# Norms batch by batch in a two-layer transformer block, and GpSimd's paddings and weight splits of the second layer's projections moved

## What was changed

In three norms the second root follows the first batch's modulations and hi copies on ScalarE, and VectorE splits the first batch to lo between the second statistics and the second root's result. VectorE gates six of the eight tiles before the first statistics, and the last two behind them. The router's matmuls go in two halves, each behind its batch's transposes. In the second layer's projections GpSimd fills most of the padding at the start of the block, and ScalarE and GpSimd take the k and v weight chunks one at a time between rotations; there and in the last part TensorE still transposes both batches before the first matmul. The first norm is called as before, except that the last hi copy of its first batch comes before the first modulation of its second.

```diff
@@ -254,15 +254,21 @@
         for t in tiles:
             sync.dma_start(self.g.x[:, t, :], self.x_dram[t * P:(t + 1) * P, :]).then_inc(self.x_in[t], 16)
 
-    def dve_stats(self, dve):
+    def dve_gate(self, dve, t):
+        if t % TT == 0:
+            dve.wait_ge(self.gate.rows_out, t // TT + 1)
+        dve.tensor_tensor(self.xn[:, t, :], self.g.y[:, t, :], self.gate.out[:, 0, t // TT, :], ALU.mult)\
+           .then_inc(self.gated, 1)
+
+    def dve_stats(self, dve, by_batch=False, split=True):
+
+
         g = self.g
         link = Chain(dve, self.chain)
+        ahead = NT - 2 if by_batch else NT
         if self.gate is not None:
-            for t in range(NT):
-                if t % TT == 0:
-                    dve.wait_ge(self.gate.rows_out, t // TT + 1)
-                dve.tensor_tensor(self.xn[:, t, :], g.y[:, t, :], self.gate.out[:, 0, t // TT, :],
-                                  ALU.mult).then_inc(self.gated, 1)
+            for t in range(ahead):
+                self.dve_gate(dve, t)
         for b in range(B):
             tiles = range(b * TT, (b + 1) * TT)
             for t in tiles:
@@ -277,6 +283,11 @@
             link(last)
             h = slice(b * TT, (b + 1) * TT)
             dve.tensor_scalar(self.var[:, h], self.mv[:, h, 1], EPS, None, ALU.add).then_inc(self.var_ready, 1)
+            if self.gate is not None and b == 0:
+                for t in range(ahead, NT):
+                    self.dve_gate(dve, t)
+            if by_batch and split and b == 1:
+                self.dve_split(dve, (0,))
             dve.wait_ge(self.std_ready, b + 1)
             link(dve.reciprocal(self.rstd[:, h], self.std[:, h]))
 
@@ -288,37 +299,43 @@
                 dve.tensor_scalar(self.xn[:, t, :], g.x[:, t, :], self.mv[:, t, 0:1], self.rstd[:, t:t + 1],
                                   ALU.subtract, ALU.mult).then_inc(self.normed, 1)
 
-    def dve_split(self, dve):
+    def dve_split(self, dve, batches=range(B)):
         g = self.g
-        for b in range(B):
+        for b in batches:
             for k in range(KT):
                 dve.wait_ge(self.split_hi, b * KT + k + 1)
                 cols = slice(b * T, (b + 1) * T)
                 dve.tensor_tensor(g.hl[:, k, cols], self.hf[:, k, cols], g.hh[:, k, cols].bitcast(F32),
                                   ALU.subtract).then_inc(self.split_lo, 1)
 
-    def act(self, act):
+    def act_root(self, act, b):
+        h = slice(b * TT, (b + 1) * TT)
+        act.wait_ge(self.var_ready, b + 1)
+        act.activation(self.std[:, h], self.var[:, h], ACT.Sqrt).then_inc(self.std_ready, 1)
+
+    def act(self, act, by_batch=False, split=True):
         g = self.g
-        for b in range(B):
-            h = slice(b * TT, (b + 1) * TT)
-            act.wait_ge(self.var_ready, b + 1)
-            act.activation(self.std[:, h], self.var[:, h], ACT.Sqrt).then_inc(self.std_ready, 1)
+        self.act_root(act, 0)
+        if not by_batch:
+            self.act_root(act, 1)
         if self.mod_ready is not None:
             act.wait_ge(*self.mod_ready)
         for b in range(B):
+            if by_batch and b:
+                self.act_root(act, b)
             for k in range(KT):
                 act.wait_ge(self.turned, b * KT + k + 1)
                 act.activation(self.hf[:, k, b * T:(b + 1) * T], g.bank[k][:, :], ACT.Identity,
                                scale=g.mod[:, self.scale, k * B + b:k * B + b + 1],
                                bias=g.mod[:, self.shift, k * B + b:k * B + b + 1]).then_inc(self.affine, 1)
-
-                if b * KT + k:
+                if split and k:
                     self.act_hi(act, b * KT + k - 1)
-        self.act_hi(act, B * KT - 1)
-
-    def pe(self, pe):
+            if split:
+                self.act_hi(act, b * KT + KT - 1)
+
+    def pe(self, pe, batches=range(B)):
         g = self.g
-        for b in range(B):
+        for b in batches:
             pe.wait_ge(self.normed, (b + 1) * TT)
             for k in range(KT):
                 if b:
@@ -807,9 +824,9 @@
         for dst, src in zip((self.w[:, :, :], self.b[:, :], self.bias[:, :], self.descend[:, :]), self.srcs):
             eng.dma_start(dst, src).then_inc(self.loaded, 16)
 
-    def pe(self, pe):
+    def pe(self, pe, b):
         pe.wait_ge(self.loaded, 64)
-        for t in range(NT):
+        for t in range(b * TT, (b + 1) * TT):
             if t % TT == 0:
                 pe.wait_ge(self.norm.affine, (t // TT + 1) * KT)
             for k in range(KT):
@@ -826,7 +843,7 @@
         link = Chain(dve, self.chain)
         over = lambda x, n: x.unsqueeze(2).to_broadcast([P, NT, n])
         each = lambda x, n: x.unsqueeze(1).to_broadcast([P, NT, n])
-        dve.wait_ge(self.logits, 1)
+        dve.wait_ge(self.logits, B)
         dve.wait_ge(self.loaded, 64)
         link(dve.tensor_tensor(self.e[:, :, :], self.bank[:, 0:NT * E0].rearrange("p (t e) -> p t e", e=E0),
                                each(self.b[:, :], E0), ALU.add))
@@ -1192,26 +1209,41 @@
 
         @block.gpsimd
         def _(pool):
-            norm.pool(pool)
-            chunks.pool(pool, range(2 * KT))
-            pool.wait_ge(chunks.split, 2 * KT)
-            for x, one in ((g.q1, 0.0), (g.k1, 1.0)):
-                rest = x[:, :, :].rearrange("p t (h s) -> p (t h) s", s=PAD)[:, :, HD1:]
-                pool.memset(rest, one).then_inc(s_["padded"], 1)
-            pool.wait_ge(norm.split_lo, B * KT)
-            pool.wait_ge(s_["padded"], 2)
-            pair = lambda x: x.rearrange("p (h i two) -> p h i two", h=H1, two=2)
-            for n, (t, c) in enumerate(rotated):
+            def pad(x, tiles, value):
+                rest = x[:, tiles, :].rearrange("p t (h s) -> p (t h) s", s=PAD)[:, :, HD1:]
+                pool.memset(rest, value).then_inc(s_["padded"], 1)
+
+            def rotate(n):
+                t, c = rotated[n]
                 dst = (g.q1 if c == 0 else g.k1)[:, t, :].rearrange("p (h s) -> p h s", s=PAD)[:, :, 0:HD1]\
                     .rearrange("p h (i two) -> p h i two", two=2)
                 cos, sin = pair(by_cos[:, n % 2, :]), pair(by_sin[:, n % 2, :])
+                m = pieces.index((t, c))
                 pool.wait_ge(s_["cos_done"], n + 1)
-                m = pieces.index((t, c))
-                if m == NT:
-                    chunks.pool(pool, range(2 * KT, 3 * KT))
                 pool.wait_ge(freed[m % 4], m // 4 + 1)
                 pool.tensor_tensor(dst[:, :, :, 0], cos[:, :, :, 0], sin[:, :, :, 1], ALU.subtract).then_inc(s_["even"], 1)
                 pool.tensor_tensor(dst[:, :, :, 1], cos[:, :, :, 1], sin[:, :, :, 0], ALU.add).then_inc(s_["odd"], 1)
+
+            pair = lambda x: x.rearrange("p (h i two) -> p h i two", h=H1, two=2)
+            pad(g.q1, slice(1, NT), 0.0)
+            pad(g.k1, slice(KT, NT), 1.0)
+            norm.pool(pool)
+            chunks.pool(pool, range(KT))
+            pool.wait_ge(norm.gated, NT)
+            pad(g.q1, slice(0, 1), 0.0)
+            pool.wait_ge(norm.split_lo, B * KT)
+            pool.wait_ge(s_["padded"], 3)
+            for n in range(NT):
+                rotate(n)
+                if n < KT:
+                    chunks.pool(pool, (KT + n,))
+            pool.wait_ge(chunks.split, 2 * KT)
+            pad(g.k1, slice(0, KT), 1.0)
+            pool.wait_ge(s_["padded"], 4)
+            for n in range(NT, 2 * NT):
+                rotate(n)
+                if n < NT + KT:
+                    chunks.pool(pool, (KT + KT + n - NT,))
 
         @block.tensor
         def _(pe):
@@ -1231,26 +1263,25 @@
         @block.scalar
         def _(act):
             chunks.act(act, range(KT))
-            norm.act(act)
-            chunks.act(act, range(KT, 2 * KT))
+            norm.act(act, by_batch=True)
             act.wait_ge(s_["trig_in"], 16)
             for n, (t, c) in enumerate(pieces):
                 if c == 2:
                     continue
                 r = rotated.index((t, c))
                 act.wait_ge(s_["mm"], n + 1)
-                if n == NT:
-                    chunks.act(act, range(2 * KT, 3 * KT))
                 if r >= 2:
                     act.wait_ge(s_["odd"], r - 1)
                 act.activation(by_cos[:, r % 2, :], g.bank[4 + n % 4][:, :], ACT.Copy,
                                scale=trig[:, c, 0, t % TT:t % TT + 1]).then_inc(s_["cos_done"], 1)
+                if r % NT < KT:
+                    chunks.act(act, ((1 + r // NT) * KT + r % NT,))
 
         @block.vector
         def _(dve):
             rows.dve(dve)
-            norm.dve_stats(dve)
-            norm.dve_split(dve)
+            norm.dve_stats(dve, by_batch=True)
+            norm.dve_split(dve, (1,))
             dve.wait_ge(norm.split_lo, B * KT)
             dve.wait_ge(s_["trig_in"], 16)
             for n, (t, c) in enumerate(pieces):
@@ -1899,21 +1930,22 @@
             @block.scalar
             def _(act):
                 router.load(act)
```

(11 more changed lines are left out.)

## The program it belongs to

```python
h = _layernorm(x, axis=-1) * (1 + ca) + sa
x = x + ga * _L0_attn_ref(h, ...)
h = _layernorm(x, axis=-1) * (1 + cb) + sb
x = x + gb * _L0_ffn_ref(h, ...)        # router, 16 experts, a shared one
...
h = _layernorm(x, axis=-1) * (1 + ca) + sa
x = x + ga * _L1_attn_ref(h, ...)       # rotary, 32 heads of 16
h = _layernorm(x, axis=-1) * (1 + cb) + sb
x = x + gb * _L1_ffn_ref(h, ...)        # h @ W.T + b, and the adapters
```

## The kernel as it stood

| | |
|---|---|
| median of 3 runs (lowest, highest) | 1748.63 us (1746.11, 1753.48) |
| the profiled execution's own time, its span | 1752.36 us, 1750.7 us |
| busy share: TensorE, VectorE, ScalarE, GpSimd | 86%, 57%, 47%, 31% |
| router norm: router's 64 matmuls | 909.71 to 920.34 us |
| projections: TensorE busy, 1345 to 1365 us | 20.00 of 20.00 us |
| VectorE's three small `n_fix` operations, router norm | 0.16, 0.16, 0.17 us |
| the same before the projections | 0.73, 1.18, 1.19 us |

### Profiler output for the unedited kernel

How to read it: one execution, slowest core, us unless ns; L and a number is a source line. 1 busy time by engine, 2 the same in 40 slices (tenths; PEclk the granted TensorE clock), 3 DMA queues, 4 the chain that set the end, 5 groups by cost and what they waited for, 6 DMA issues and landing times. The chain is left out here.

```text
span 1750.7 us, 24205 instructions
## 1 busy us (share of the span) xinstructions
PE 1513.5 (86%) x8152; PEld 1156.3 (66%) x8152; DVE 1006.1 (57%) x2495; ACT 822.3 (47%) x1812; POOL 536.6 (31%) x469
## 2 busy tenths in 40 slices
PE   6699999999999999998746999999939877776868
PEld 2577788777887788777534888886627533333557
DVE  5466666666666666666464454454482455554354
ACT  2376667666676666666421222222133155555141
POOL 0553424334343424322021132122049011111350
PEclk9799999999999999999956999999959899999779
DMA  5210101101020101000012123122020000000111
GB/s 192 85 49 13 46 10 37 31 13 43 2 54 13 43 13 37 19 1 1 1 50 74 54 68 94 54 66 60 1 72 1 1 1 1 1 1 1 52 45 42
DMA packets 34703, 63.13 MB, mean 36 GB/s; under 512 B 4621, under 2 KB 4621, under 8 KB 34595
## 3 DMA queue, kind: packets, MB, share of 16 engines
q1 hardware_dynamic: 33875, 61.70, 11.5%
q10 hardware_dynamic: 720, 0.06, 0.0%
HBM read 59.64 MB, written 2.11 MB: 35 GB/s over the span
## 5 line engine op out<-in xcount | busy, mean ns | idle before, releaser
L543 POOL TENSOR_TENSOR a_turned<-a_by_cos,a_by_sin 128x512 f32<-128x512 f32 x80 | 103.1, 1289 | 406.3 <-DVE a_by_sin L725 406.3
L683 ACT ACTIVATE a_probs<-a_probs,a_negmax 128x128 f32<-128x128 f32 (+3 forms) x256 | 143.1, 559 | 125.3 <-DVE a_negmax L742 124.1
L1483 DVE CUSTOM_DVE_ANT_0 banks<-banks,shade 128x128 f32<-128x128 f32 (+3 forms) x256 | 117.2, 525 | 90.2 <-PE banks L1363 90.2
L742 DVE CUSTOM_DVE_ANT_0 a_probs<-banks,shade 128x128 f32<-128x128 f32 (+3 forms) x256 | 124.5, 486 | 72.9 <-PE banks L95 69.5
L935 POOL TENSOR_TENSOR e_w_lo<-e_raw,e_w_hi 128x512 fp32r<-128x512 f32 x54 | 72.2, 1358 | 248.7 <-ACT e_w_hi L929 248.7
L691 ACT ACTIVATE a_probs<-a_probs,a_rsum 128x128 f32<-128x128 f32 (+3 forms) x256 | 140.7, 550 | 0.0
L758 DVE TENSOR_TENSOR a_pt_lo<-banks,a_pt_hi 128x512 fp32r<-128x512 f32 x160 | 105.3, 682 | 33.7 <-ACT a_pt_hi L698 33.1
L1431 ACT ACTIVATE a_probs<-banks 128x512 f32<-128x512 f32 (+1 forms) x192 | 85.5, 532 | 76.7 <-PE banks L1374 76.7
L725 DVE TENSOR_TENSOR a_by_sin<-a_plain,a_table 64x512 f32<-64x512 f32 x160 | 119.2, 745 | 2.2
L93 PE MATMUL banks<-a_wo_hi,a_o_hi 128*128 128x512 f32 x256 | 107.0, 418 | 15.0 <-issue 15.0
L1003 ACT ACTIVATE e_silu<-banks,e_bias_now 128x512 f32<-128x512 f32 x36 | 24.8, 690 | 189.0 <-PE banks L95 189.0
(11 more groups left out here) (263 smaller groups left out, 4018.2 us busy)
## 6 DMA issues: line engine op xcount, KB each, us to landing
a_raw<-in_chunks SPq DMA_DIRECT2D x72, 256.0 KB, 2.7
e_raw<-in_expert_chunks SPq DMA_DIRECT2D x54, 256.0 KB, 2.7
m_wmod<-in_wmod SPq DMA_DIRECT2D x6, 1024.0 KB, 13.3
m_wmod<-in_wmod SPq DMA_DIRECT2D x24, 256.0 KB, 3.6
k<-in_l_chunks SPq DMA_DIRECT2D x16, 256.0 KB, 4.6
x_first<-in_x SPq DMA_DIRECT2D x8, 256.0 KB, 7.6
a_raw<-in_wv_chunks SPq DMA_DIRECT2D x8, 256.0 KB, 2.7
x<-in_x SPq DMA_DIRECT2D x8, 256.0 KB, 5.0
```

The lines of the kernel that those rows point to most:

```text
L543: pool.tensor_tensor(turned[:, n % 2, :], by_cos[:, :], by_sin[:, :], ALU.add).then_inc(s_["roped"], 1)
L683: act.activation(p_, p_, ACT.Exp, scale=-1.0, bias=negmax[:, n % ring:n % ring + 1], accum_out=rowsum[:, n % ring:n % ring + 1]).then_inc( ...
L742: dve.tensor_tensor_reduce(out=probs[:, unit % 2, h, 0:w], in0=score_banks[n % 3][:, 0:w], in1=g.shade[:, TT * P - w:], scale=-1.0, scalar ...
L1483: dve.tensor_tensor_reduce(out=unmasked, in0=unmasked, in1=g.shade[:, TT * P - w:], scale=-1.0, scalar=-NEG, op0=ALU.add, op1=ALU.min, acc ...
```

## On the chip

Run time stayed within half a per cent, up by 0.40%.

The changed kernel took 1755.9 us (median of 20 runs, 1749.62 to 1758.72); the kernel before, in its own 20 runs, 1748.66 us. The ratio is 1.0040, with a 95% interval from 1.0029 to 1.0051: 7 us slower, between 5 and 9.

What follows compares the result with a forecast made beforehand. It took a short chain at each norm, from VectorE statistics through root, normalisation, transposes and modulation to matmuls, as the bound. +3, +2, -1.3 and about 0 summed to about +3.7 us, so 1752 us, range 1745 to 1758.

Steps and rivals of the forecast that it cites:

- +3 us forecast: Last norm: the second root waits for the first batch's ScalarE work, so the second batch ends near 1687 against 1684.07.
- +2 and -1.3 us forecast: Second layer's projections: second transposes start near 1308 instead of 1306.44, +2 us; one TensorE wait on GpSimd vanishes, -1.3 us.
- the first term: Projections: late gates may bring the first batch 1.6 us forward, but the second transposes start later, +2 us.
- about 0 forecast: Router's norm: splitting the router by batch fills TensorE's gap while the second batch comes later, about 0.
- The slower end it named: Each norm: GpSimd's early paddings and late adds stretch VectorE's small operations, about 1760 us; chance of slower 0.11.

## Review

### Why the prediction was right in direction and range, and its sum half the size

**Main cause.** The change issues each second root on ScalarE behind the first batch's four modulations and four hi copies, and puts VectorE's split of the first batch ahead of the second batch's chain. In all three norms the second batch was ready for its transposes some 9.9 us after the first batch's transposes began, where it was 6.2 us before: 3.7 us later. In the last norm 3.1 us of that are the root's place on ScalarE, and 0.6 us the split, behind which VectorE takes up the root (read from the timelines; no run separates the two). With the three second roots issued right behind the first batch's second modulation, the splits behind the second batch and the router's matmuls behind both transposes, and all else of the change kept, the kernel took 1.0008 of the time before (0.9992 to 1.0024) in place of 1.0040 (1.0029 to 1.0051). In the profiles the last part became 3.9 us shorter by that (92.34 against 96.24 us), the block of the projections 3.2 us (102.37 against 105.59), and the router's part stayed the same (58.68 against 58.71): the delay reached the end in the first two.

**Forecast and outcome.** The prediction said 1752 us, within half a per cent, with a range of 1745 to 1758. Measured were 1755.9 us, ratio 1.0040: inside the range and inside half a per cent, the latter only just (the interval reaches 1.0051). The sum was +3.7 us; measured were +7.

**The last norm: +3 us forecast, right.** The prediction followed the second root behind eight ScalarE operations. It put the root near 1677.3 and the end of the second batch near 1687; they came at 1677.70 and 1687.59. The last part took 96.24 us with the change and 95.83 with the last norm alone changed, and 92.24 to 92.85 us where this norm was as before: 3.5 us from mean to mean. With the second root early it took 92.81 us.

**The projections: +2 and -1.3 us forecast; the first term was mis-sized.** The step that failed is that moving two tile gates behind the first statistics brings the first batch 1.6 us forward. Its transposes started 23.57 us after the start of the block, against 23.39 to 23.41 us in four executions with the block put back, whose first four matmuls were as fast (1.95 us): nothing was won. The statistics did begin 5.5 us earlier (8.39 against 13.87 us after the start), but from there to the transposes it took 15.18 us in place of 9.54. The two late gates stand in front of the first batch's reciprocal on VectorE, about 0.9 us; the rest went in longer operations and a wait of 0.5 us for GpSimd's additions, while GpSimd adds the last tiles and splits weights: VectorE's small operations took 1.0 to 1.2 us, and the normalisation 4.22 us, where the second batch's, with GpSimd idle, took 0.16 and 1.91 us. (That GpSimd is what slows them is read from the timeline; no run isolated it.) The Trainium skill, page "SBUF — State Buffer", section "SBUF: two separate sides", says that VectorE and GpSimd share a pair of ports under an exclusive lock, held for a whole instruction, when the VectorE operation has two inputs in SBUF and GpSimd reads there too, or runs in a two-port mode. By that rule a short operation of VectorE can wait for one GpSimd instruction, and the trace agrees: the stretched ones last up to 1.19 us, nearly the 1.28 us of one weight split (5.10 us for four). With the second root's delay behind that, the first projection came 4.2 to 4.4 us later, not 2. Against that, the wait inside the projections vanished as forecast, and it was 1.3 us in one execution and 2.3 to 2.4 us in four others. At like clocks the block lost 1.1 us in one comparison and 2.4 us in another, not 0.7.

**The router's norm: about 0 forecast; it holds at the low clock and is open otherwise.** The prediction let the router's first half fill TensorE's gap and set the late second batch against it. The first half does start earlier (904.93, against 909.71 for the whole router before). The second half needs the second batch's modulation, and that stands behind the late transposes: it started at 917.03 and ended at 923.06, 46.43 us after the start of the part, against 43.52 before. The part took 58.71 and 58.33 us with the change, and 54.17 to 55.80 us in three executions without it. But these do not compare alike: without the change the router ran at a granted clock of 0.65 to 0.66, with it at 0.50 in its first half and 0.59 and 0.63 in its second. In a fourth execution without the change the clock was 0.50 throughout the router, the part's first four matmuls took 3.78 us as they did with the change (1.98 to 3.42 us in the three), and the part took 59.26 us. Had the second half run at 0.50 too, the part with the change would have taken some 59.5 us (an estimate from 13.68 us for the 64 matmuls at that clock), so there the halves make good the late second batch, as forecast. What they make good is seen with the router in one piece behind both transposes: at 0.50 it ended 27.03 us after the first transposes began, against 23.35 us with this norm as before. The first router matmuls ran at 0.50 in all four profiles with this norm batch by batch and in one of the four without; whether the change lowers the clock there is not shown. The norm alone measured 1.0009 (0.9992 to 1.0025), which does not settle its size.

**The slower end it named** was GpSimd stretching VectorE's small operations. That happened in the norm before the projections, where it took back most of what the late gates won, but it is not the main cause of the slower kernel: in the last norm, which has neither late additions nor paddings, the part lost 3.3 us with that norm alone changed, and the whole change with early roots kept the stretched operations and ended at 1.0008 (0.9992 to 1.0024).

**What stays open.** With the last norm, the router's norm and the projections' block changed one at a time, the medians rose by 2.9, 2.0 and 1.0 us, 5.9 in sum (4.9 by the ratios of 1.0013, 1.0009 and 1.0006), each with an interval of about 3 us to either side. They agree with the 7 us, but the shares of the router and of the projections are not settled to better than a microsecond or two.

### What to carry to other kernels

When one batch is sent ahead of another on an in-order engine, look for the short instruction that starts the other batch's chain (here a root of 0.2 us) and keep it in front of the first batch's long work; place it where its input is ready, not at the border between batches. Work moved into an idle stretch of one engine can be paid for by its neighbour: look at what the other engine does there before counting the gain. Where single executions differ by more than the change, measure the parts that it touches in each profile and compare like clocks.

### What the runs showed of the hardware

TensorE's granted clock falls differently in executions of the same code: 64 router matmuls took 10.6 us at a mean of 0.66 and 13.7 us at 0.50 (1.2 GHz of 2.4) throughout, in both cases right behind the two batches' transposes, and the four matmuls at the head of the projections' block, behind a gap of some 2.4 us, 1.95 or 3.75 us. These two alone shift a part of the kernel by 3 us and 1.8 us, which is the size of what the change does in one norm. The mean of 0.66 is a stretch at each level: before the change the router's matmuls ran at 1.00 until 912 us and at 0.50 from 914 us to their end.

Not every operation of VectorE becomes longer beside GpSimd's work: the statistics of four tiles took 2.46 us beside GpSimd's additions and 2.47 us with GpSimd idle (before the projections, in the kernel before), where the normalisation of four tiles took 4.22 and 1.91 us.
